# Two heads and one tile of keys per step, in place of one head and two tiles, in a 16-batch attention

## The chip, the cores and the metric

The program runs on one core of a Trainium2 chip. A core has five engines that work side by side, each with its own queue of instructions, kept in step by semaphores: TensorE (PE in the rows; its weight loads are PEld), VectorE (DVE), ScalarE (ACT), GpSimd (POOL), and SyncE (SP), which issues most transfers. The metric is the device time of one execution in microseconds (us), lower is better, as the median of repeated runs.

## The reference, cut to what matters

Two layers are computed, each a mixing stage and a feed-forward stage. The change is inside the second layer's attention:

```python
    def _L1_xattn_ref(query, key, value, Wq, bq, Wk, bk, Wv, bv, Wo, bo):   # (16, 256, 512) each
        q_in = query.transpose(0, 2, 1)
        ...
        q = _split_heads(jnp.einsum('bsf,of->bso', q_in, Wq) + bq)          # 16 heads of 16
        k = _split_heads(jnp.einsum('bsf,of->bso', k_in, Wk) + bk)
        v = _split_heads(jnp.einsum('bsf,of->bso', v_in, Wv) + bv)
        scores = jnp.einsum('bhqd,bhkd->bhqk', q, k) * scale                # 512 x 512 for each head
        attn = jax.nn.softmax(scores, axis=-1)
        out = jnp.einsum('bhqk,bhkd->bhqd', attn, v)
        ...
        out = jnp.einsum('bsf,of->bso', out, Wo) + bo
        return out.transpose(0, 2, 1)
    ...
    x = x + _L1_xattn_ref(_layernorm(x, axis=-1), ctx_2048, ctx_2048, L1_xattn_Wq, ...)
```

So for 16 sequences (batches) of 512 positions with 16 heads, a softmax over 512 keys for each query, weighted sums of values, and an output projection that is added to x.

## The kernel before

`program` runs the stages one after the other: the first layer's convolution-like attention, a quantized feed-forward, then `layer1_attention` (`softmax_attention`), which is what the change touches, and a mixture-of-experts stage.

`softmax_attention` works on one batch b at a time, and pipelines the next two beside it: while the exponentials and weighted sums of b are made, the row maxima of b+1 are found, and queries, keys and values of b+1 and b+2 are projected. Queries and keys are held as bf16 parts stacked into 96 rows (`qs`, `ks`, two slots of batches each).

A batch is 32 steps (`STEPS`). In a step TensorE does

- two *maxima matmuls* of batch b+1 (`chunk`, L1442): 128 queries by 512 keys of one head into `pm[0]` or `pm[1]`; VectorE reduces each to a row maximum (L1247), and the next but one waits for that;
- two *exponent matmuls* of batch b (`mixed`, L1476): 128 keys by 512 queries into one of the two halves of `pex[0]` or `pex[1]`, with three more rows that subtract the maxima. ScalarE then makes one exponential of 128 x 1024 (`step`, L1362) into `pT`; the exponent matmuls of step n wait for the exponential of step n-2;
- in every second step, a group of four *weighted sums* (`av`, L1459), one for each of four heads, 128 keys by 512 queries, float32, side by side in four strips of 32 columns of the array, into the accumulator `pav`.

Four heads are a group g (0 to 3), and `pav` gathers one group over the four tiles of keys. Then ScalarE copies it out (`o_out`, L1335) to `on[g % 2]`, GpSimd sends it to memory (task g, L1286), and the sums of the next group may start `pav` anew, once the copy is done (semaphore `o_out`). `pav` is single.

Before the change a step is one head and two tiles of keys; a *unit* (`u`, eight in a batch) is four heads and two tiles, four steps. Its sums come in two halves (`k` 0 and 1) one and three steps into the next unit. The copy of group g stands behind the exponential of step 12+8g, and the first sums of the next group at the end of step 13+8g. The second half of the last unit's sums is the task `l` at step 0 of the next batch, and the copy of group 3 the task `o` at step 1.

At a batch's end (`rows`) VectorE splits the maxima into three bf16 parts, TensorE transposes them (L1488), ScalarE copies them (L1369), and SyncE sends them in three transfers into three rows of `qs` (L1177); the first exponent matmul of the next batch waits for these (`mrow_in`).

The tasks of `SIDE` are hung on steps: v, q, k are projections (L1418, L1428) and a, Q, K what ScalarE (and for Q, K GpSimd) does with them; n normalizes x; d, t, s, u, r divide the sums by the denominators; y is the output projection (L1434) and w, p, e add it to x and gather its statistics; g sends the sums of a group. ScalarE, VectorE, GpSimd and TensorE each take their tasks in this order, and go on only when the semaphore at hand is there.

## Time and profile before

| | us |
|---|---|
| median of 3 runs (2856.67 to 2862.70) | 2857.91 |
| the profiled execution | 2862.31 |
| its span | 2860.5 |

| engine | busy us | share of the span |
|---|---|---|
| TensorE matmuls | 2350.9 | 82% |
| TensorE weight loads | 1122.0 | 39% |
| VectorE | 1761.0 | 62% |
| GpSimd | 1241.8 | 43% |
| ScalarE | 1176.8 | 41% |

The span is what lies between the first and the last instruction; the time of the same execution is 1.8 us longer. Busy shares are means over very different stages: what the attention is worth is read from its own stretch, 1060 to 2138 us. In the rows in order of time, one row merges instructions of the same kind that follow each other (x8 is eight). The weighted sums appear as eight matmuls for four calls (L1459). The end of a matmul is modelled, so its start is the safer number; the start of the next shows how long a group held the engine.

### The profile page before, as it was taken

The page shows a single profiled execution, that of the slowest core. Times are in us where ns is not written, and L with a number is a line of the kernel's source. Part 1 is how long each engine was busy: PE and PEld are TensorE (multiplying, and loading weights), DVE is VectorE, ACT ScalarE, POOL GpSimd, SP SyncE. Part 2 cuts the span into 40 slices and gives each one's busy share as a digit, 9 for nine tenths or more (in the row PEclk, how much of TensorE's full clock was granted, in tenths as well). Part 3 has the DMA queues.
Part 4 walks back from the last instruction along what each step waited for, and adds up shares of the span by engine and source line. Part 5 has one row for each costly group of instructions (what it writes and reads, how often), then busy time and mean ns, then how long its engine had stood idle before and what let it go on. Part 6 is the DMA issues. An engine that isn't in the chain of part 4 may idle for free. (4 is left out here: it accounts for less than half of the span.)

```text
span 2860.5 us, 38844 instructions
## 1 busy us (share of the span) xinstructions
PE 2350.9 (82%) x10792; PEld 1122.0 (39%) x10792; DVE 1761.0 (62%) x3764; ACT 1176.8 (41%) x1622; POOL 1241.8 (43%) x1737
## 2 busy tenths in 40 slices
PE   5898995688888689999999999999976666499992
PEld 4666664344444322222222222222213443355551
DVE  7899998566766576666666666666723343244441
ACT  5323523344444325555555555555562111133330
POOL 2777770344444313333333333333112777455552
PEclk9999997899999869999999999999997677799996
DMA  6433425991000264555555555555416642599997
GB/s 237 129 110 110 154 66 206 277 314 74 0 0 0 46 109 100 108 105 105 110 105 104 107 110 111 107 107 108 79 45 179 247 184 91 147 266 271 267 248 149
DMA packets 255873, 385.82 MB, mean 135 GB/s; under 512 B 36708, under 2 KB 144740, under 8 KB 253713
## 3 DMA queue, kind: packets, MB, share of 16 engines
q1 hardware_dynamic: 205520, 276.78, 38.2%
q0 software_dynamic: 50240, 107.80, 15.3%
q8 instruction: 40, 0.66, 0.1%
q14 instruction: 73, 0.59, 0.1%
HBM read 215.49 MB, written 202.10 MB: 146 GB/s over the span
## 5 line engine op out<-in xcount | busy, mean ns | idle before, releaser
L1247 DVE TENSOR_REDUCE att_mx<-att_pm 128x1 f32<-128x512 f32 x1024 | 645.0, 682 | 375.6 <-PE att_pm L1442 372.9
L1362 ACT ACTIVATE att_pT<-att_pex 128x1024 f32<-128x1024 f32 x512 | 524.4, 1031 | 431.9 <-PE att_pex L1476 430.1
L1442 PE MATMUL att_pm<-att_ks,att_qs 96*128 96x512 bf16 x1024 | 403.8, 395 | 43.7 <-DVE att_mx L1247 12.0
L1476 PE MATMUL att_pex<-att_qs,att_ks 99*128 99x512 bf16 x1024 | 384.7, 382 | 17.3 <-DMA att_qs<-att_mrow 15.7
L448 PE MATMUL ssm_y<-arena 128*128 128x288 f32 x1280 | 326.3, 412 | 37.9 <-DVEq L497 11.1
L1459 PE MATMUL att_pav<-att_pT,att_va 128*32 128x512 f32 x2048 | 273.4, 606 | 23.3 <-ACT att_on L1335 19.6
L1276 POOL TENSOR_TENSOR att_pad<-att_zero 128x1 f32<-128x1 f32 x112 | 21.5, 192 | 619.1 <-ACT att_on L1335 504.3
L448 PEld LDWEIGHTS ssm_y<-arena 128*128 128x128 f32 x1280 | 241.2, 192 | 122.8 <-POOL arena L391 27.8
L1442 PEld LDWEIGHTS att_pm<-att_ks,att_qs 96*128 96x128 bf16 x1024 | 99.5, 97 | 446.9 <-DVE att_mx L1247 381.9
L1575 POOL DMA_INDIRECT slot_rows<-route_xr,route_target x192 | 187.1, 975 | 99.3 <-issue 57.4
L900 ACT ACTIVATE ffn_th<-ffn_pg,ffn_cc 128x512 f32<-128x512 f32 x128 | 88.1, 689 | 245.0 <-PE ffn_pv L956 245.0
L782 DVE TENSOR_TENSOR ffn_hm<-ffn_th,ffn_pv 128x512 f32<-128x512 f32 x128 | 87.4, 683 | 120.9 <-ACT ffn_th L900 120.9
L956 PE MATMUL ffn_pg<-arena,ffn_xqT 128*128 128x512 bf16 x512 | 133.5, 384 | 27.1 <-PE ffn_po L977 16.9
L485 DVE TENSOR_REDUCE qT<-arena 128x1024 f32 (+1 forms) x128 | 152.3, 1190 | 0.0
L1320 POOL TENSOR_TENSOR att_prt<-att_qf,att_prt 128x512 bf16<-128x512 f32 x64 | 73.8, 1153 | 166.2 <-ACT att_prt L1355 166.1
L390 POOL TENSOR_TENSOR arena<-arena 128x512 f32<-128x512 f32 x128 | 133.2, 1041 | 19.2 <-ACT arena L351 17.4
L1476 PEld LDWEIGHTS att_pex<-att_qs,att_ks 99*128 99x128 bf16 x1024 | 98.4, 98 | 107.9 <-issue 46.8
L853 POOL TENSOR_TENSOR ffn_pad<-ffn_zero 128x1 f32<-128x1 f32 x128 | 24.9, 195 | 263.7 <-DVE ffn_sc L799 249.5
L1795 POOL DMA_INDIRECT out<-moe_y,moe_iy x64 | 98.9, 1545 | 89.6 <-DVE moe_y L1844 68.9
L956 PE MATMUL ffn_pv<-arena,ffn_xqT 128*128 128x512 bf16 x512 | 132.3, 381 | 0.0
L1795 POOL DMA_INDIRECT side_sum<-moe_y,moe_iy x64 | 98.7, 1543 | 70.2 <-DVE moe_y L1844 46.9
L977 PE MATMUL ffn_po<-arena,ffn_hqT 128*128 128x512 bf16 x512 | 117.2, 382 | 13.5 <-PE ffn_px L946 11.6
(253 smaller groups left out, 3880.1 us busy)
## 6 DMA issues: line engine op xcount, KB each, us to landing
slot_rows<-ffn_blank SPq DMA_DIRECT2D x8, 4616.0 KB, 45.7
moe_xg<-slot_rows SPq DMA_DIRECT2D x64, 577.0 KB, 6.6
qk_parts<-att_prt SPq DMA_DIRECT2D x64, 384.0 KB, 2.5
att_qs<-qk_parts SPq DMA_DIRECT2D x192, 128.0 KB, 4.4
att_ks<-qk_parts SPq DMA_DIRECT2D x192, 128.0 KB, 7.1
ssm_wf<-in_L_ffn_w_gv SPq DMA_DIRECT2D x16, 1024.0 KB, 7.1
weighted<-att_on POOLq DMA_DIRECT2D x64, 256.0 KB, 4.8
moe_wu<-in_L_ffn_w_up SPq DMA_DIRECT2D x48, 256.0 KB, 5.6
```

The costliest lines, as they stand in the source:

```text
L390: nc.gpsimd.tensor_tensor(o[:, :, 0:PAIRS - HALF].rearrange("p b (i d) -> p b i d", d=ND - 1), first, second, ALU.mult).then_inc(kv_done, 1)
L448: i = nc.tensor.matmul(py[lt][:, half * NBH:(half + 1) * NBH, 0:PAIRS], strip[:, s, (lt - mt) * P:(lt - mt + 1) * P], kv[:, s, mt, half * ...
L485: nc.vector.tensor_reduce(qT[:, lt, :, bass.ds(HD0 * h, HD0)], tm[:, :, 0:HD0, :], AX.X, ALU.add).then_inc(out_done, 1)
L956: i = nc.tensor.matmul(ps[j % 2][:, :], xqT[:, s, k, :], w1T[:, k, col:col + L], start=(k == 0), stop=(k == LT - 1))
L977: i = nc.tensor.matmul(po[:, :], hqT[:, s, k, :], w2T[:, k, :], start=(k == 0), stop=(k == HT - 1))
L1247: nc.vector.tensor_reduce(mx[:, c:c + 1], pm[c % 2][:, :], AX.X, ALU.max).then_inc(S["mx_out"], 1)
L1362: nc.scalar.activation(pT[:, u % 2, h, :, :], pex[h % 2][:, :, :], ACT.Exp, scale=SCALE).then_inc(S["ex_out"], 1)
L1442: nc.tensor.matmul(pm[c % 2][:, :], qs[0:KS, s, j, q * P:(q + 1) * P], ks[0:KS, s, j, :], start=True, stop=True).then_inc(S["mx_mm"], 1)
L1459: mm = nc.tensor.matmul(pav[32 * i:32 * i + 32, :], va[:, s, 2 * half + k, (GH * g + i) * VW:(GH * g + i) * VW + 32], pT[:, half, i, k, :] ...
L1476: mm = nc.tensor.matmul(pex[h % 2][:, k, :], ks[0:KS + PARTS, s, GH * (u // 2) + h, key * P:(key + 1) * P], qs[0:KS + PARTS, s, GH * (u // ...
L1575: nc.gpsimd.indirect_dma_start(out=rows[:, :], out_offset=bass.IndirectOffsetOnAxis(ap=target[:, g % XR, i, k:k + 1], axis=0), in_=xr[:, g ...
L1795: nc.gpsimd.indirect_dma_start(out=(acc, side)[e % 2][:, :], out_offset=bass.IndirectOffsetOnAxis(ap=iy[:, s, j:j + 1], axis=0), in_=y[:, ...
```

## The change

A step now takes two heads and one tile of keys: heads 4g + 2 pair and the next one, tile u % 4. A unit is four heads and one tile, two steps, sixteen in a batch. `pT` keeps two units, each half as large. The sums of a unit (`av(b, s, u)`) are one group of four matmuls, issued at the end of the following unit, at step 2u+3, and the last at step 31 after those of the unit before it; the task `l` is gone. Each group waits for the exponentials (`ex_out`), and signals `pT_free`; ScalarE waits for `pT_free` every second step. The copies of groups 0, 1 and 2 stand behind the exponentials of steps 9, 17 and 25, that of group 3 is a task of step 0, and its sending (`g3`) one of step 1.

```diff
-    U = 2 * NG
-    STEPS = GH * U
+    U = 4 * NG
+    STEPS = 2 * U
...
-    SIDE = {0: ("l0", "v0"), 1: ("o0", "a0"), 2: ("g3", "n0"), 3: ("v1",), 4: ("a1", "d0"), 5: ("q0",), 6: ("Q0",), 8: ("q1",),
+    SIDE = {0: ("o3", "v0"), 1: ("g3", "a0"), 2: ("n0",), 3: ("v1",), 4: ("a1", "d0"), 5: ("q0",), 6: ("Q0",), 8: ("q1",),
...
-        pT = st.sb("pT", [P, 2, GH, 2, L])
+        pT = st.sb("pT", [P, 2, GH, L])
...
             def o_out(b, g):
-                act.wait_ge(S["pT_free"], U * b + 2 * g + 4)
+                act.wait_ge(S["pT_free"], U * b + 4 * g + 6)
...
             def step(b, s, n):
-                u, h = n // GH, n % GH
+                u, pair = n // 2, n % 2
                 act.wait_ge(S["ex_mm"], STEPS * b + n + 1)
-                if h == 0:
+                if pair == 0:
                     act.wait_ge(S["pT_free"], U * b + u + 1)
-                nc.scalar.activation(pT[:, u % 2, h, :, :], pex[h % 2][:, :, :], ACT.Exp, scale=SCALE).then_inc(S["ex_out"], 1)
-                if h == 0 and u in (3, 5, 7):
-                    o_out(b, (u - 3) // 2)
+                nc.scalar.activation(pT[:, u % 2, 2 * pair:2 * pair + 2, :], pex[pair][:, :, :], ACT.Exp, scale=SCALE).then_inc(S["ex_out"], 1)
+                if n in (9, 17, 25):
+                    o_out(b, (n - 9) // 8)
...
-            def av(b, s, u, k):
-
-                g, half = u // 2, u % 2
-                if k == 0:
-                    pe.wait_ge(S["ex_out"], 2 + STEPS * b + GH * (u + 1))
-                if half == 0 and k == 0:
+            def av(b, s, u):
+
+                g, key_tile = u // 4, u % 4
+                pe.wait_ge(S["ex_out"], 2 + STEPS * b + 2 * (u + 1))
+                if key_tile == 0:
                     pe.wait_ge(S["o_out"], NG * b + g + 1)
...
                 for i in range(GH):
-                    mm = nc.tensor.matmul(pav[32 * i:32 * i + 32, :], va[:, s, 2 * half + k, (GH * g + i) * VW:(GH * g + i) * VW + 32],
-                                          pT[:, half, i, k, :], start=(half == 0 and k == 0), stop=(half == 1 and k == 1))
-                if k == 1:
-                    mm.then_inc(S["pT_free"], 1)
+                    mm = nc.tensor.matmul(pav[32 * i:32 * i + 32, :], va[:, s, key_tile, (GH * g + i) * VW:(GH * g + i) * VW + 32],
+                                          pT[:, u % 2, i, :], start=(key_tile == 0), stop=(key_tile == LT - 1))
+                mm.then_inc(S["pT_free"], 1)
...
-                    key = 2 * (u % 2) + k
-                    mm = nc.tensor.matmul(pex[h % 2][:, k, :], ks[0:KS + PARTS, s, GH * (u // 2) + h, key * P:(key + 1) * P],
-                                          qs[0:KS + PARTS, s, GH * (u // 2) + h, :], start=True, stop=True)
+                    head = GH * (u // 4) + 2 * pair + k
+                    mm = nc.tensor.matmul(pex[pair][:, k, :], ks[0:KS + PARTS, s, head, (u % 4) * P:(u % 4 + 1) * P],
+                                          qs[0:KS + PARTS, s, head, :], start=True, stop=True)
                 mm.then_inc(S["ex_mm"], 1)
-                if h % 2 == 1 and u > 0:
-                    av(b, s, u - 1, h // 2)
+                if pair == 1 and u > 0:
+                    av(b, s, u - 1)
                 if n == STEPS - 1:
-                    av(b, s, u, 0)
+                    av(b, s, u)
```

How the instructions stand, on the two engines that the prediction speaks of. First TensorE at the end of an even batch of the loop, before: the exponent matmuls of step 31 (`att_pex1`), the sums (`att_pav`), the transposes (`identb`), the projection v0, and the first maxima matmul (`att_pm0`) and exponent matmul of the next batch.

```order
L1476 MATMUL att_pex1<-att_qs,att_ks 128x512
L1459 MATMUL att_pav<-att_pT,att_va 32x512 x4
L1453 REGISTER_ALU
L1459 MATMUL att_pav<-att_pT,att_va 32x512 x4
L1405 REGISTER_ALU
L1488 MATMUL att_pmisc<-identb,att_mp 128x128 x2
L1459 MATMUL att_pav<-att_pT,att_va 32x512 x4
L1418 MATMUL att_pmisc<-WT,att_cx 128x256 x4
L1439 REGISTER_ALU
L1102 ISA
L1442 MATMUL att_pm0<-att_ks,att_qs 128x512
```

The same place after, with the line numbers of the new file (L1455 are the sums, L1483 the transposes, L1415 the projection).

```order
L1471 MATMUL att_pex1<-att_qs,att_ks 128x512
L1455 MATMUL att_pav<-att_pT,att_va 32x512 x4
L1449 REGISTER_ALU
L1455 MATMUL att_pav<-att_pT,att_va 32x512 x4
L1405 REGISTER_ALU
L1483 MATMUL att_pmisc<-identb,att_mp 128x128 x2
L1415 MATMUL att_pmisc<-WT,att_cx 128x256 x4
L1436 REGISTER_ALU
L1102 ISA
L1439 MATMUL att_pm0<-att_ks,att_qs 128x512
```

The group of sums that stood between the transposes and the projection is gone. It stands in step 3 of the batch, before a step without sums:

```order
L1442 MATMUL att_pm0<-att_ks,att_qs 128x512
L1474 REGISTER_ALU
L1476 MATMUL att_pex1<-att_qs,att_ks 128x512
L1102 REGISTER_ALU
L1442 MATMUL att_pm1<-att_ks,att_qs 128x512
L1476 MATMUL att_pex1<-att_qs,att_ks 128x512
```

and after, where what follows the last exponent matmul of step 3 is the sums of unit 0:

```order
L1439 MATMUL att_pm0<-att_ks,att_qs 128x512
L1469 REGISTER_ALU
L1471 MATMUL att_pex1<-att_qs,att_ks 128x512
L1102 REGISTER_ALU
L1439 MATMUL att_pm1<-att_ks,att_qs 128x512
L1471 MATMUL att_pex1<-att_qs,att_ks 128x512
L1451 REGISTER_ALU
L1455 MATMUL att_pav<-att_pT,att_va 32x512 x4
L1102 REGISTER_ALU
```

Then ScalarE, from the end of that batch to step 1 of the next, before: the maxima copy (`att_mrow`), exponential 0 (`att_pex0`), the copy of group 3 (`att_on`), the values.

```order
L1369 COPY att_mrow<-att_pmisc 128x256
L1362 ACTIVATE att_pT<-att_pex0 128x1024
L1335 COPY att_on<-att_pav 128x512
L1346 COPY att_va<-att_pmisc 128x16x16 x2
L1362 ACTIVATE att_pT<-att_pex1 128x1024
```

and after:

```order
L1369 COPY att_mrow<-att_pmisc 128x256
L1335 COPY att_on<-att_pav 128x512
L1362 ACTIVATE att_pT<-att_pex0 128x1024
L1346 COPY att_va<-att_pmisc 128x16x16 x2
L1362 ACTIVATE att_pT<-att_pex1 128x1024
```

The copy of group 3 has moved ahead of exponential 0. Last, ScalarE from step 8 to step 12 before, with two projections' activations (`att_qf`, `att_prt`) and the copy of group 0 behind the exponential of step 12:

```order
L1362 ACTIVATE att_pT<-att_pex0 128x1024
L1354 ACTIVATE att_qf<-att_pmisc,bq 128x512
L1355 ACTIVATE att_prt<-att_pmisc,bq 128x512
L1362 ACTIVATE att_pT<-att_pex1 128x1024
L1362 ACTIVATE att_pT<-att_pex0 128x1024
L1362 ACTIVATE att_pT<-att_pex1 128x1024
L1354 ACTIVATE att_qf<-att_pmisc,bk 128x512
L1355 ACTIVATE att_prt<-att_pmisc,bk 128x512
L1362 ACTIVATE att_pT<-att_pex0 128x1024
L1335 COPY att_on<-att_pav 128x512
```

and after, where it stands behind the exponential of step 9:

```order
L1362 ACTIVATE att_pT<-att_pex0 128x1024
L1354 ACTIVATE att_qf<-att_pmisc,bq 128x512
L1355 ACTIVATE att_prt<-att_pmisc,bq 128x512
L1362 ACTIVATE att_pT<-att_pex1 128x1024
L1335 COPY att_on<-att_pav 128x512
L1362 ACTIVATE att_pT<-att_pex0 128x1024
L1362 ACTIVATE att_pT<-att_pex1 128x1024
L1354 ACTIVATE att_qf<-att_pmisc,bk 128x512
L1355 ACTIVATE att_prt<-att_pmisc,bk 128x512
L1362 ACTIVATE att_pT<-att_pex0 128x1024
```

## Rows read from the trace of the kernel before

**Rows 1.** Stretches: busy us (instructions) by engine, clock, DMA share, GB/s.
```profile
1191.23:2027.03 835.80, 780.01 (x3580) 239.77 (x3577) 544.82 (x1008) 476.92 (x588) 278.94 (x360) 1.00 0.55 108
```

**Rows 2.** Waits of TensorE, 1060 to 2090: total us, times, longest us.
```profile
PE att_pav L1459 <- ACT att_on L1335: 16.1, 45, 0.4
...
PE att_pex L1476 <- DMA att_qs<-att_mrow: 12.9, 14, 1.3
```

**Rows 3.** TensorE in time: start, us, engine, line, operation [idle before <- releaser].
```profile
1288.61 1.06 PE L1459 MATMUL att_pav<-att_pT,att_va 128*32 128x512 f32 x8
...
1292.43 1.06 PE L1459 MATMUL att_pav<-att_pT,att_va 128*32 128x512 f32 x8 [0.45 <-ACT att_on L1335]
...
1321.18 1.06 PE L1459 MATMUL att_pav<-att_pT,att_va 128*32 128x512 f32 x8
...
1324.89 1.06 PE L1459 MATMUL att_pav<-att_pT,att_va 128*32 128x512 f32 x8 [0.33 <-ACT att_on L1335]
...
1328.20 2.25 PE L1459 MATMUL att_pav<-att_pT,att_va 128*32 128x512 f32 x16
```

**Rows 4.** ScalarE and one exponent matmul in time, same batch.
```profile
1284.95 2.19 ACT L1362 ACTIVATE att_pT<-att_pex 128x1024 f32<-128x1024 f32 x2
...
1289.83 0.38 PE L1476 MATMUL att_pex<-att_qs,att_ks 99*128 99x512 bf16 x1
...
1324.26 0.58 ACT L1335 COPY att_on<-att_pav 128x512 f32<-128x512 f32 x1
...
1328.31 1.02 ACT L1362 ACTIVATE att_pT<-att_pex 128x1024 f32<-128x1024 f32 x1 [0.31 <-PE att_pex L1476]
```

**Rows 5.** All engines in time at a batch boundary.
```profile
1260.89 0.28 PE L1488 MATMUL att_pmisc<-identb,att_mp 128*128 128x128 bf16 x2
...
1261.11 1.07 PE L1459 MATMUL att_pav<-att_pT,att_va 128*32 128x512 f32 x8
...
1261.29 0.37 ACT L1369 COPY att_mrow<-att_pmisc 128x256 bf16<-128x256 bf16 x1 [1.45 <-PE att_pmisc L1488]
...
1262.10 1.99 PE L1418 MATMUL att_pmisc<-WT,att_cx 128*128 128x256 f32 x8
...
1265.19 0.39 PE L1476 MATMUL att_pex<-att_qs,att_ks 99*128 99x512 bf16 x1 [0.87 <-DMA att_qs<-att_mrow]
```

**Rows 6.** TensorE in time, end of step 3 to the projection behind step 4.
```profile
1270.72 0.38 PE L1476 MATMUL att_pex<-att_qs,att_ks 99*128 99x512 bf16 x1
...
1271.23 0.39 PE L1442 MATMUL att_pm<-att_ks,att_qs 96*128 96x512 bf16 x1
...
1272.83 1.98 PE L1428 MATMUL att_pmisc<-att_xn,WT 128*128 128x512 f32 x4 [0.39 <-ACT att_va L1346]
```

**Rows 7.** A write of sums, bytes moved by windows, transposes, and last maxima transfer.
```profile
2095.70 0.56 POOL L1286 DMA_DIRECT2D weighted<-att_on  x1
...
2096.80:2097.00 0.20, 0.20 (x2) 0.00 (x0) 0.00 (x0) 0.20 (x1) 0.00 (x0) 0.50 0.89 348
...
2097.40:2097.60 0.20, 0.20 (x2) 0.11 (x2) 0.00 (x0) 0.07 (x1) 0.00 (x0) 0.50 0.44 164
...
1330.38 0.28 PE L1488 MATMUL att_pmisc<-identb,att_mp 128*128 128x128 bf16 x2
...
1333.60:1333.80 0.20, 0.20 (x3) 0.00 (x0) 0.00 (x0) 0.00 (x0) 0.00 (x0) 1.00 0.37 76
```

**Rows 8.** The last batch: in time, and clock by windows.
```profile
2093.34 1.04 PE L1476 MATMUL att_pex<-att_qs,att_ks 99*128 99x512 bf16 x4 [2.85 <-DMA att_qs<-att_mrow]
...
2094.00:2096.00 2.00, 1.32 (x4) 0.13 (x2) 0.00 (x0) 2.00 (x3) 0.43 (x2) 0.63 0.00 0
...
2099.58 1.92 PE L1459 MATMUL att_pav<-att_pT,att_va 128*32 128x512 f32 x8
...
2100.00:2102.00 2.00, 2.00 (x11) 0.31 (x4) 0.00 (x0) 0.71 (x1) 0.35 (x1) 0.66 0.58 138
...
2111.49 3.90 ACT L1362 ACTIVATE att_pT<-att_pex 128x1024 f32<-128x1024 f32 x4 [0.85 <-PE att_pex L1476]
```

More of the change, by code:

```diff
@@ L1050, in softmax_attention @@
     PIECES = ("q0", "Q0", "k0", "K0", "q1", "Q1", "k1", "K1")
-    SIDE = {0: ("l0", "v0"), 1: ("o0", "a0"), 2: ("g3", "n0"), 3: ("v1",), 4: ("a1", "d0"), 5: ("q0",), 6: ("Q0",), 8: ("q1",),
+    SIDE = {0: ("o3", "v0"), 1: ("g3", "a0"), 2: ("n0",), 3: ("v1",), 4: ("a1", "d0"), 5: ("q0",), 6: ("Q0",), 8: ("q1",),
             9: ("Q1", "t0"), 10: ("s0",), 11: ("k0",), 12: ("K0",), 13: ("u0",), 14: ("k1", "g0"), 15: ("K1",), 18: ("r0",), 20: ("y0",),
             21: ("w0", "g1"), 22: ("p0",), 23: ("y1", "e0"), 24: ("w1",), 25: ("p1",), 26: ("e1",), 29: ("g2",)}
-    BATCH = {"l0": -1, "o": -1, "g3": -1, "d": -1, "t": -1, "s": -1, "u": -1, "r": -1, "y": -1, "w": -1, "p": -1, "e": -1, "g": 0, "v": 1, "a": 1,
+    BATCH = {"o": -1, "g3": -1, "d": -1, "t": -1, "s": -1, "u": -1, "r": -1, "y": -1, "w": -1, "p": -1, "e": -1, "g": 0, "v": 1, "a": 1,
              "n": 2, "q": 2, "k": 2, "Q": 2, "K": 2}
@@ L1407, in task @@
             def task(b, s, kind, j):
-                if kind == "l":
-                    av(b, s, U - 1, 1)
-                    return
                 if kind not in "vqky":
@@ L1458, in av @@
                 for i in range(GH):
-                    mm = nc.tensor.matmul(pav[32 * i:32 * i + 32, :], va[:, s, 2 * half + k, (GH * g + i) * VW:(GH * g + i) * VW + 32],
-                                          pT[:, half, i, k, :], start=(half == 0 and k == 0), stop=(half == 1 and k == 1))
-                if k == 1:
-                    mm.then_inc(S["pT_free"], 1)
+                    mm = nc.tensor.matmul(pav[32 * i:32 * i + 32, :], va[:, s, key_tile, (GH * g + i) * VW:(GH * g + i) * VW + 32],
+                                          pT[:, u % 2, i, :], start=(key_tile == 0), stop=(key_tile == LT - 1))
+                mm.then_inc(S["pT_free"], 1)
             def mixed(b, s, n, more):
-                u, h = n // GH, n % GH
+                u, pair = n // 2, n % 2
                 if type(b) is int and (b, n) == (0, 0):
```

## The prediction

> **What bounds the kernel now.** I read the stretches first. The attention of layer 1 runs from 1060 us to 2138 us of the span, sixteen batches of one sequence each. In the stretch of its twelve steady batches, 2 to 13 [rows 1], TensorE is busy 780 of 836 us, VectorE 545, ScalarE 477, at a granted clock of 1.00: TensorE is the engine whose idle time counts. Next, what it waits for [rows 2]: over batches 0 to 14 the largest entry is the weighted sums (L1459) waiting for ScalarE's copy of the accumulator (L1335), 16.1 us in 45 waits, three in each of 15 batches; then the first exponent matmul of a batch, waiting for the transferred row maxima, 12.9 us in 14 waits, 1.3 us at most.
>
> Third, TensorE in order of time [rows 3]. From one group of weighted sums to the next (two steps: four maxima matmuls, four exponent matmuls, one group) is a cycle. 1324.89 to 1328.20 is 3.31 us, without a wait for the copy; 1321.18 to 1324.89 has one and is 3.71; 1288.61 to 1292.43 is 3.82. A copy therefore costs 0.40 us of cycle where the row notes 0.33 of waiting, and 0.51 where it notes 0.45. The wait is there because before.py reads the accumulator out after the first exponential of a unit, and TensorE wants to overwrite it one step later: ScalarE starts the copy at 1324.26 [rows 4], it takes 0.58, and the sums that overwrite come at 1324.89, 0.05 after its end.
>
> **The order of the sums and the copies.** In the new order a unit is four heads by one tile of keys, complete after two steps, and its sums are issued at step 2u+3. The four sums of a group thus end at step 8g+9, the copy stands behind that step's exponential, and the next sums come at step 8g+11: two steps instead of one. Take the odd step of a cycle as it runs now. The sums start 0.11 us before the exponential of their own step (1328.20 [rows 3], 1328.31 [rows 4]) and take 1.0, the exponential 1.02, so the copy can begin about 1.1 us after the sums start and ends at about 1.7. The next sums stand 3.31 us behind: 1.6 us to spare. The one copy that meets other ScalarE work is that of group 0, in step 9, behind the two activations of a projection. There exponentials 9 and 10 run from 1284.95 to 1287.14 [rows 4]; with the copy between them the second ends 0.5 later, 1287.6. Exponent matmul 12, which needs it, runs at 1289.83 [rows 4]. Gain for a copy: the mean wait, 16.1/45 = 0.36 [rows 2], and the 0.06 by which the two cycles above exceed their waits: 0.42, so 1.27 for a batch and 19.0 over 15 batches. Bounds: 16.1 (the waits alone [rows 2]) and 19.0, or nothing if another wait steps in (below).
>
> **The sums that leave the batch boundary.** Before, the last group of sums of a batch (task l) stands behind the transposes of the maxima, in the time in which the maxima travel. At 1260.89 the transposes, 1261.11 the sums, 1.0 us, 1262.10 the projection, and the first exponent matmul only at 1265.19, 0.87 idle [rows 5]. That start is set by the transposes, ScalarE's copy (1261.29) and the transfer, none of which is moved. So taking the sums away gains nothing there; TensorE's idle time grows by 0.4 here, as the projection may start once the maxima copy is out (1261.29 + 0.37 = 1261.66), and nowhere by more than the 1.0 that leaves. The same 1.0 us now stands in step 3. What lies there [rows 6]: step 3 ends at 1270.94 (its last matmul begins at 1270.72 and the next may follow 0.22 later), step 4 starts at 1271.23, held up by VectorE's reductions, and the projection behind step 4 starts at 1272.83 after 0.39 of waiting for ScalarE's copy of the values. With the sums inserted from 1271.03 to 1272.03 the reductions are out of the way, step 4 takes 4 x 0.22 and ends at 1272.91. 0.08 us late, and a little for the issue: I take 0.15. Bounds 0 and 1.0 (nothing of it covered). 15 x 0.15 = 2.3 us lost.
>
> **The end of a batch.** The sums of the last two units both stand in step 31, and the last waits for the last exponential, before and now; the number of groups there is the same. Nothing changes.
>
> **The copy of group 3 and its transfer.** It moves from behind exponential 0 of the next batch to ahead of it, right behind the maxima copy, so at 1261.66. ScalarE has nothing else to do there, as its next exponential needs the matmuls of 1265. But GpSimd then sends the sums to memory while the maxima travel. GpSimd's issue follows the copy's end by 0.2 (1262.45), and the bytes of such a transfer move from 1.1 to 1.9 us after its issue (issue 2095.70, bytes from 2096.8 [rows 7]; four windows of 0.2 us hold them, the first and the last stand there): 1263.55 to 1264.35. The last of the three maxima transfers moved 3.2 to 3.4 us after the transposes (1333.6, transposes 1330.38 [rows 7]), so 1264.1 to 1264.3 here. They meet, and the exponent matmul waits for the loser. No row shows the two together. Bounds: 0, and 0.85, the whole write first. The maxima come in its last quarter, so I take 0.2: 15 boundaries, 3.0 us lost. The Trainium skill (DMA: Bandwidth & Descriptors, the paragraph on arbitration) says that each DMA engine takes turns between its queues but empties a whole packet, of many descriptors, before it turns; by that rule the upper bound is the value, and the loss 12.8 instead of 3.0.
>
> **More waits in the code.** Each group of sums now has its own wait for the exponentials, every second one was without before. Groups with and without one stand at the same 3.31 us [rows 3], and the exponent matmuls of the same step have waited for the same exponential: nothing. ScalarE's wait for a free half of pT comes every two steps instead of four, for sums that stand ahead of the exponent matmuls it waits for anyway: nothing. Exponentials, matmuls and reductions keep number and shape.
>
> **The last batch** has no maxima matmuls and goes by ScalarE and TensorE together. The second exponential behind each of its three copies starts late, as TensorE was held: 0.85 us of idle ScalarE [rows 8]. With two steps of room I count 0.65 of it back for each, 2.0. The last group of sums no longer stands between the last exponential's sums and the final copy: 1.0 back. In its steps 0 to 5 the clock is at 0.50 (1.2 GHz), where a group of sums takes 1.92 (2099.58 [rows 8]), so the one moved to step 3 costs up to that; I take 1.0. Together 2.0 gained.
>
> **Sum.** -19.0 + 2.3 + 3.0 - 2.0 = -15.7 us. The profiled execution took 2862.3 us (its span 2860.5 and 1.8 around it), 4.4 above the median of 2857.9; the change is taken off the median: 2842 us. With both unknown costs at their ends it is 2857.9 - 21 = 2837, or 2857.9 + 15 x (1.0 + 0.85 - 1.27) - 2.0 = 2865.
>
> **Rivals.**
> *The write of the sums goes first.* As forecast, but each boundary pays 0.85. 15 x (0.85 + 0.15 - 1.27) = -4.0, less 2.0: 2852. For it: the two transfers are due within the same microsecond. Against: only the third transfer has to wait, and by the rows the write is three quarters over by then. It is the packet rule of the Trainium skill cited above. Chance 0.12.
> *The wait is moved, not removed.* The copy now needs sums of the same step, and ScalarE stands on it in front of exponential 8g+10; if that made TensorE wait as long at step 12, 20 or 28, the 19.0 would be gone: 2857.9 + 2.3 + 3.0 - 2.0 = 2861, no change. For it: ScalarE takes work in order and the projection's activations are near. Against: 1.6 us and 2.2 us to spare above. Chance 0.09.
> *The clock falls at the boundaries: slower.* TensorE's idle time ahead of a batch's first exponent matmul is 0.87 in [rows 5] and 1.3 at most [rows 2], and the clock stays at 1.00 [rows 1]. At the last boundary it is 2.85 [rows 8], and the clock goes to 0.50: 0.63 as a mean over 2094 to 2096 puts the fall at 2094.5, 0.66 over 2100 to 2102 the rise at 2101.4, 6.9 us. The change lengthens the common gap to some 1.3 us and the longest to at most 1.3 + 1.0 = 2.3. If that sufficed, each of 14 boundaries would lose up to half of 6.9: 14 x 3.4 = 48 us, 2842 + 48 = 2890. It decides somewhere between a gap of 1.3, where the clock stays, and one of 2.85, where it falls; most gaps stay by the first. Chance 0.07.
>
> **Chances.** The forecast holds 0.72, its own range 2836 to 2849. Less than 0.2% (5.7 us) either way can't be told from no change, so faster means under 2852.2. That holds the forecast and half of the first rival, and a little of the rest: 0.79. Within 0.2%: the other half and the second rival, 0.13. Slower: the clock and the far end of the unknown costs, 0.08. The range of 8 in 10 is 2833 to 2855.
>
> **What would show it.** Right: no wait of the sums for the copy of the accumulator in batches 0 to 14, cycles of 3.31 throughout (and a further 1.8 where a projection stands), the first sums of a batch between steps 3 and 4, the projection behind step 4 at most 0.2 later against the transposes, and 68.6 us from transposes to transposes in place of 1330.38 - 1260.89 = 69.5. The first exponent matmul at 4.3 us after the transposes, or up to 0.85 later if the write goes first. Wrong: a granted clock under 1.00 behind a boundary; a new wait for exponentials at steps 12, 20, 28; or sums in step 3 followed by a later projection.

## The result, and the profile after

The changed kernel takes 2846.50 us (median of 5 runs, 2841.51 to 2850.71), the kernel before, on the same chip, 2862.70 (5 runs, 2856.67 to 2866.05). The ratio is 0.9952, with a 95% interval of 0.9937 to 0.9967: faster by some half per cent. The same pair measured a second time, with more runs (7 and 12), gave 2853.61 and 2860.58, ratio 0.9971, 0.9958 to 0.9983. The forecast was 2842, its own range 2836 to 2849; the first median lies in it, the second, 7.0 us under its own kernel before, above it. The profiled execution took 2850.71, span 2848.6; that of before 2862.31, span 2860.5.

The page of the changed kernel, its span, its engines and the three groups of instructions that matter (busy us, mean ns of one, idle time before them and what ended most of it):

```profile
span 2848.6 us, 39002 instructions
...
PE 2343.0 (82%) x10792; PEld 1124.0 (39%) x10792; DVE 1761.5 (62%) x3764; ACT 1184.9 (42%) x1622; POOL 1241.2 (44%) x1737
...
L1362 ACT ACTIVATE att_pT<-att_pex 128x1024 f32<-128x1024 f32 x512 | 523.1, 1028 | 412.8 <-PE att_pex L1471 412.6
...
L1471 PE MATMUL att_pex<-att_qs,att_ks 99*128 99x512 bf16 x1024 | 387.0, 385 | 31.9 <-DMA att_qs<-att_mrow 31.1
...
L1455 PE MATMUL att_pav<-att_pT,att_va 128*32 128x512 f32 x2048 | 274.1, 607 | 2.4 <-ACT att_pT L1362 0.6
```

Shapes, counts and durations of the matmuls and exponentials are what they were. The weighted sums (L1455 now) no longer wait for ScalarE's copy, and the exponent matmuls (L1471) wait for the maxima 31.1 us in all. TensorE's waits over the stretch of [rows 2]:

```profile
PE att_pex L1471 <- DMA att_qs<-att_mrow: 31.1, 15, 4.3
...
PE att_pex L1471 <- ACT att_pT L1362: 0.3, 1, 0.3
```

Against [rows 2] the 16.1 us in 45 waits for the copy are gone, and the wait for the maxima has grown (this total holds 15 waits, the one into the last batch among them; [rows 2] has 14). Part of what the new place of the copies gave, the batch boundaries took: that is the story of this case. In stretches, the twelve batches that answer to [rows 1], then three single batches from transposes to transposes:

```profile
1184.09:2012.92 828.83, 775.30 (x3580) 243.47 (x3577) 545.19 (x1008) 483.80 (x588) 278.11 (x360) 0.99 0.57 108
...
1184.09:1254.33 70.24, 65.74 (x302) 21.01 (x299) 45.43 (x84) 40.35 (x49) 23.18 (x30) 0.98 0.55 107
1254.33:1322.79 68.46, 64.24 (x303) 20.07 (x299) 45.43 (x84) 40.25 (x49) 23.18 (x30) 1.00 0.56 110
...
1736.72:1807.32 70.60, 65.75 (x302) 20.96 (x299) 45.42 (x84) 40.45 (x49) 23.18 (x30) 0.98 0.55 106
```

Twelve batches went from 835.8 to 828.8 us. The middle row is the batch that was forecast at 68.6. The two around it are longer, at a granted clock of 0.98; over the twelve it is 0.99, where [rows 1] had 1.00. Of batches 1 to 13, ten keep the full clock: eight take 68.5 to 68.7, two 69.1. TensorE in time within an undisturbed batch (its first exponent matmul, the sums in step 3 and the projection behind step 4, then two groups of sums without a projection between them), and, at the top, the place at which the clock fell:

```profile
1189.07 0.39 PE L1471 MATMUL att_pex<-att_qs,att_ks 99*128 99x512 bf16 x1 [1.95 <-DMA att_qs<-att_mrow]
...
1190.68 0.38 PE L1471 MATMUL att_pex<-att_qs,att_ks 99*128 99x512 bf16 x1
...
1191.44 0.63 PE L1471 MATMUL att_pex<-att_qs,att_ks 99*128 99x512 bf16 x1
...
1192.72 2.79 PE L1415 MATMUL att_pmisc<-WT,att_cx 128*128 128x256 f32 x8
...
1604.46 0.39 PE L1471 MATMUL att_pex<-att_qs,att_ks 99*128 99x512 bf16 x1 [2.23 <-DMA att_qs<-att_mrow]
...
1610.19 1.07 PE L1455 MATMUL att_pav<-att_pT,att_va 128*32 128x512 f32 x8
...
1612.07 1.90 PE L1425 MATMUL att_pmisc<-att_xn,WT 128*128 128x512 f32 x4
...
1627.76 1.06 PE L1455 MATMUL att_pav<-att_pT,att_va 128*32 128x512 f32 x8
...
1631.07 1.07 PE L1455 MATMUL att_pav<-att_pT,att_va 128*32 128x512 f32 x8
```

The last two rows are 3.31 us apart with no bracket: the cycle of [rows 3] without its wait, over a place where a copy used to cost 0.40 to 0.51. The sums of step 3 stand at 1610.19, and the projection behind step 4 starts without waiting, 7.61 us after the first exponent matmul; before it was 7.64 (1272.83 [rows 6] less 1265.19 [rows 5]). The top rows are the other thing: two exponent matmuls of 0.38, then 0.63, and a projection of 2.79 where 1.89 to 1.99 is usual. The granted clock there, in windows of 2 us (the columns of [rows 1]):

```profile
1188.00:1190.00 2.00, 0.93 (x5) 0.41 (x5) 0.29 (x1) 0.00 (x0) 1.11 (x3) 1.00 0.29 85
1190.00:1192.00 2.00, 1.87 (x7) 0.54 (x6) 2.00 (x5) 1.99 (x4) 0.84 (x2) 0.78 1.16 160
1192.00:1194.00 2.00, 2.00 (x7) 1.37 (x5) 1.70 (x4) 1.52 (x2) 0.00 (x0) 0.50 1.16 162
1194.00:1196.00 2.00, 2.00 (x9) 1.35 (x8) 0.24 (x1) 0.00 (x0) 0.00 (x0) 0.87 1.00 205
```

From 1.00 to 0.50 (2.4 to 1.2 GHz) and back: the means are short of full speed by 0.22, 0.50 and 0.13 of 2 us each, 1.7 us, so 3.4 us at half clock. TensorE had idled 1.95 us before 1189.07, worked again for two microseconds, and only then fell.

The boundary at 1322.79, all engines, shows what [rows 5] shows of one before:

```profile
1322.79 0.29 PE L1483 MATMUL att_pmisc<-identb,att_mp 128*128 128x128 bf16 x2
...
1323.19 0.37 ACT L1369 COPY att_mrow<-att_pmisc 128x256 bf16<-128x256 bf16 x1 [1.45 <-PE att_pmisc L1483]
...
1323.63 1.76 SPq L1177 DMA_DIRECT2D att_qs<-att_mrow  x3
...
1323.74 0.59 ACT L1335 COPY att_on<-att_pav 128x512 f32<-128x512 f32 x1 [0.18 <-issue]
...
1324.54 0.56 POOL L1286 DMA_DIRECT2D weighted<-att_on  x1
...
1327.73 0.39 PE L1471 MATMUL att_pex<-att_qs,att_ks 99*128 99x512 bf16 x1 [1.83 <-DMA att_qs<-att_mrow]
```

The maxima copy still starts 0.4 us after the transposes, but the first exponent matmul comes 4.94 us after them. At the same boundary before (transposes at 1330.38 [rows 7]) it was 4.42. GpSimd issues the write 1.75 us after the transposes, while the maxima travel. The packets of the two queues in windows of 0.2 us (packets, MB, share of the 16 DMA engines); q1 carries the maxima of SyncE, q0 GpSimd's write. The six windows are 1325.4:1325.6, 1325.6:1325.8 (two rows), 1325.8:1326.0, 1326.0:1326.2, 1326.2:1326.4 (two rows) and 1326.4:1326.6 (two rows):

```profile
q1 hardware_dynamic: 78, 0.02, 41.1%
...
q0 software_dynamic: 14, 0.06, 76.0%
q1 hardware_dynamic: 2, 0.00, 0.8%
...
q0 software_dynamic: 18, 0.07, 94.7%
...
q0 software_dynamic: 21, 0.09, 114.8%
...
q0 software_dynamic: 17, 0.05, 68.5%
q1 hardware_dynamic: 8, 0.00, 7.1%
...
q1 hardware_dynamic: 69, 0.01, 38.4%
q0 software_dynamic: 10, 0.00, 2.5%
```

The first row is the end of the second of the three transfers. From 1325.8 to 1326.2 no packet of the maxima moves while the write fills all the engines; the last transfer follows as the write ends, 3.4 to 3.8 us after the transposes, where in [rows 7] it was 3.2 to 3.4. It is late by 0.3, and the exponent matmul by 0.5. (The pause is not all the write's doing: in the kernel before, too, 0.4 us lie between the second and the third transfer.)

Six of the fourteen boundaries look like this. The other eight, that of [rows 5] among them (now at 1254.33), do not: there GpSimd issues the write 1.48 us after the transposes, and its bytes begin ahead of the second transfer of the maxima. The packets of the two queues in 1257.1:1257.3 and 1257.3:1257.5:

```profile
q0 software_dynamic: 16, 0.07, 91.8%
q1 hardware_dynamic: 17, 0.00, 9.5%
...
q0 software_dynamic: 16, 0.07, 90.9%
q1 hardware_dynamic: 20, 0.01, 11.2%
```

They move side by side, about one small packet for each large one. So the second transfer is stretched over the write, and the third runs on behind it. The exponent matmul comes 4.70 us after the transposes, 4.30 in [rows 5]. Over all fourteen boundaries the delay is 0.5 in the mean, 0.55 in the eight and 0.45 in the six.

Three boundaries are longer for a second reason. At 1599.13 (exponent matmul 5.34 after the transposes) the windows 1602.8:1603.0 and 1603.2:1603.4 hold

```profile
q14 instruction: 1, 0.01, 9.7%
...
q1 hardware_dynamic: 5, 0.00, 2.5%
```

and between them nothing moves: the last packets of the maxima come 0.4 us behind the others, and a packet of instructions moves ahead of them. The kernel before has three such boundaries as well (4.75 to 5.06 us). In the twelve profiles of this case there are 30, and each has such a packet beside it; that the one holds up the other is likely by this, but no run sets it apart.

**Where the time went.** The attention is taken from its first transposes to the last pair of output projections: 1099.5 us before, 1088.2 after, 11.3 less. Cut at the transposes (T), the first exponent matmul (E) and the projection behind step 4 (Q) of each batch, and set beside the forecast's terms, cut the same way:

| part | forecast | measured |
|---|---|---|
| Q to T, batches 0 to 13 (the copies of groups 0 to 2) | -17.8 | -19.1 |
| E to Q, batches 0 to 13, undisturbed part (the sums in step 3) | +2.1 | -0.1 |
| E to Q, the clock falls of three batches | 0 | +4.4 |
| E to T, batch 14 (both) | -1.1 | -0.5 |
| T to E, batches 1 to 14 (the write beside the maxima) | +2.8 | +7.1 |
| T to E, batch 0 | 0 | -0.2 |
| the last batch | -1.8 | -2.8 |
| sum | -15.8 | -11.2 |

What lies outside the attention is untouched by the change, and yet differs: in the twelve profiles of this case the part ahead of the first transposes took 1045.7 to 1056.8 us, and the part behind the last projections 700.3 to 710.0. So below, kernels are compared by their attention in the profile as well as by the ratio.

### The profile page after: what moved, and what is told of

The parts are those of the page before. It is cut to its first block and busy times, and to the rows that moved or that the text cites. A ratio compares the mean times of both kernels' runs of the same rounds, so it can differ in the third digit from the quotient of the medians.

```text
span 2848.6 us, 39002 instructions
## 1 busy us (share of the span) xinstructions
PE 2343.0 (82%) x10792; PEld 1124.0 (39%) x10792; DVE 1761.5 (62%) x3764; ACT 1184.9 (42%) x1622; POOL 1241.2 (44%) x1737
## 3 DMA queue, kind: packets, MB, share of 16 engines
q0 software_dynamic: 50240, 107.80, 15.7%
## 5 line engine op out<-in xcount | busy, mean ns | idle before, releaser
L1471 PE MATMUL att_pex<-att_qs,att_ks 99*128 99x512 bf16 x1024 | 387.0, 385 | 31.9 <-DMA att_qs<-att_mrow 31.1
L1455 PE MATMUL att_pav<-att_pT,att_va 128*32 128x512 f32 x2048 | 274.1, 607 | 2.4 <-ACT att_pT L1362 0.6
L485 DVE TENSOR_REDUCE qT<-arena 128x1024 f32 (+1 forms) x128 | 152.2, 1190 | 0.0
L1471 PEld LDWEIGHTS att_pex<-att_qs,att_ks 99*128 99x128 bf16 x1024 | 98.9, 98 | 123.6 <-issue 54.5
L390 POOL TENSOR_TENSOR arena<-arena 128x512 f32<-128x512 f32 x128 | 133.3, 1041 | 17.8 <-ACT arena L351 16.1
```

The source lines that it names most:

```text
L390: nc.gpsimd.tensor_tensor(o[:, :, 0:PAIRS - HALF].rearrange("p b (i d) -> p b i d", d=ND - 1), first, second, ALU.mult).then_inc(kv_done, 1)
L485: nc.vector.tensor_reduce(qT[:, lt, :, bass.ds(HD0 * h, HD0)], tm[:, :, 0:HD0, :], AX.X, ALU.add).then_inc(out_done, 1)
L1455: mm = nc.tensor.matmul(pav[32 * i:32 * i + 32, :], va[:, s, key_tile, (GH * g + i) * VW:(GH * g + i) * VW + 32], pT[:, u % 2, i, :], star ...
L1471: mm = nc.tensor.matmul(pex[pair][:, k, :], ks[0:KS + PARTS, s, head, (u % 4) * P:(u % 4 + 1) * P], qs[0:KS + PARTS, s, head, :], start=Tr ...
```

## The experiments

All edits are to the changed kernel. In the numbers, "gap" is TensorE's recorded idle time ahead of a batch's first exponent matmul, and "a fall" a batch in which the clock goes to 0.50 behind it (batches 1 to 14; into the last batch it falls in every profile).

**The copy and its write moved back behind exponential 0.** Only these tasks move.

```diff
-    SIDE = {0: ("o3", "v0"), 1: ("g3", "a0"), 2: ("n0",), ...
+    SIDE = {0: ("v0",), 1: ("o3", "a0"), 2: ("g3", "n0"), ...
```

> The changed kernel with the copy of group 3 and its write put back where they were (copy a task of step 1, behind exponential 0; write one of step 2). Theory A (the write of group 3 collides with the transfer of the maxima): the first exponent matmul stands 4.3 to 4.5 us after the transposes again, in place of 4.7 to 5.3, the undisturbed period falls from 68.5 to about 68.0, and the gap ahead of that matmul from 1.7-2.3 to 1.2-1.9 us, so fewer falls of the clock (0 to 1 in place of 3 in a profile). About 7 us faster than the changed kernel. Theory B (the later start comes from taking the sums out of the boundary, or from the engines' waits): the first exponent matmul stays at 4.7 or more, no gain.

Measured: 2834.24 us, ratio 0.9902 (0.9875 to 0.9928). The first exponent matmul comes 4.48 us after the transposes in the mean, before the change 4.46, in the changed kernel 4.97; gaps are 1.19 to 1.95, with one fall (behind a gap of 1.64). The attention takes 1079.5, 8.7 less than the changed kernel: 6.9 of it at the fourteen boundaries, some 3 in two falls fewer, and 1.5 given back elsewhere by the copy behind exponential 0 (7.73 from the first exponent matmul to the projection in place of 7.61, in batches 2 to 13). The 0.5 a boundary comes from the copy or its write. Which of the two, the next run tells.

**The copy stays early, the write waits.** GpSimd sends group 3 only when the first exponent matmuls of the next batch are done, which is when the maxima have landed.

```diff
+                    if j == NG - 1 and not (type(b) is int and b == B - 1):
+                        pool.wait_ge(S["ex_mm"], STEPS * (b + 1) + 1)
```

> The changed kernel, the copy of group 3 left at step 0, but GpSimd sends it only once the first exponent matmuls of the next batch are done. Theory A (the write collides with the maxima): as the copy put back, first exponent matmul 4.3 to 4.5 us after the transposes, about 7 us faster than the changed kernel. If the copy itself on ScalarE were what delays the maxima, this run would stay at 4.7 or more while putting the copy back would not.

Measured: 2832.14 us, ratio 0.9909 (0.9876 to 0.9942). All engines at a boundary of this run:

```profile
1588.42 0.28 PE L1485 MATMUL att_pmisc<-identb,att_mp 128*128 128x128 bf16 x2
...
1589.33 0.59 ACT L1337 COPY att_on<-att_pav 128x512 f32<-128x512 f32 x1
...
1592.86 0.39 PE L1473 MATMUL att_pex<-att_qs,att_ks 99*128 99x512 bf16 x1 [1.33 <-DMA att_qs<-att_mrow]
...
1593.90 0.56 POOL L1288 DMA_DIRECT2D weighted<-att_on  x1
```

The copy starts 0.91 us after the transposes, as in the changed kernel (0.95), and the exponent matmul 4.44 after them. The mean is 4.46. So the copy is harmless and the write is the cause, the whole of the 0.5. Waits of TensorE over 1060 to 2090:

```profile
PE att_pex L1473 <- DMA att_qs<-att_mrow: 23.5, 15, 3.9
```

7.6 less than the 31.1 above. Gaps are 1.40 in the mean, and none of the 14 batches has a fall, though the longest gap is 2.18. Attention 1076.0, 12.2 less: 7.6 for the write, 4.4 for the three falls.

**The gap filled with work.** Five matmuls whose output is overwritten stand ahead of TensorE's wait for the maxima. They add to the computation and change nothing of it.

```diff
+                        if more:
+                            for _ in range(FILL):
+                                nc.tensor.matmul(pm[1][:, :], qs[0:KS, 1 - s, 0, 0:P], ks[0:KS, 1 - s, 0, :], start=True, stop=True)
```

> The changed kernel with five more matmuls of 96x128 by 96x512 after the first maxima matmul of each batch, into the maxima's second buffer before it is used (their output is overwritten): 1.1 us of TensorE work inside the gap. Clock theory (the falls of the clock come from the longer gap): no window in batches 1 to 14 under 1.00, periods of 68.5 to 69.1 throughout, no 70.0 to 70.6, about 5 us faster than the changed kernel, with the first exponent matmul where it is (4.7 to 5.3). Rival (the falls have nothing to do with the gap): still 2 to 4 falls, and no gain.

Measured: 2842.44 us, ratio 0.9929 (0.9901 to 0.9957). The write still collides (4.97 from transposes to exponent matmul), the gaps go down to 1.22 at most, and no batch has a fall. Attention 1085.3, 2.9 less: 4.4 for the falls, and 1.8 paid back in batch 0, where the clock is at 0.50 and the five matmuls are not hidden (6.39 instead of 4.53). The changed kernel has seven falls in the 28 boundaries of its two profiles, the kernels with five filling matmuls, this one and the one further down, none in 28. So the falls hang on TensorE's idleness at the boundary, and cost what the table above says.

**The copies one step later.** They stand behind exponentials 10, 18 and 26, which leaves one step of room, as before the change, though at other steps of the batch.

```diff
-                if n in (9, 17, 25):
-                    o_out(b, (n - 9) // 8)
+                if n in (10, 18, 26):
+                    o_out(b, (n - 10) // 8)
```

> The changed kernel with the copies of groups 0, 1 and 2 behind the exponentials of steps 10, 18 and 26 in place of 9, 17 and 25, one step ahead of the sums that overwrite, as in the kernel before. If the gain came from the removed wait for the copy, the waits of the sums for the copy return, 0.33 to 0.5 each, the periods grow by 1.2 to 1.4 us to about 69.8, and the kernel is 17 to 20 us slower than the changed one, slightly slower than the one before. If the gain came from something else, periods stay at 68.5.

Measured: 2864.47 us, ratio 1.0013 (0.9999 to 1.0027): the gain is gone. TensorE's waits over 1060 to 2090, then two groups of sums in time, the second waiting:

```profile
PE att_pav L1455 <- ACT att_on L1335: 7.0, 19, 0.6
```

```profile
1649.15 1.06 PE L1455 MATMUL att_pav<-att_pT,att_va 128*32 128x512 f32 x8
...
1652.96 1.06 PE L1455 MATMUL att_pav<-att_pT,att_va 128*32 128x512 f32 x8 [0.44 <-ACT att_on L1335]
```

The wait for the copy is back, and a cycle with it takes 3.81 instead of 3.31. But only one of the three copies of a batch pays so much. Group 0's costs nothing, since a projection lies between steps 10 and 11 and covers it, and the cycle with group 2's takes 3.71 (without a wait noted in its row) where it takes 3.62 in the changed kernel. So undisturbed batches are 0.6 us longer, not 1.2 to 1.4: 69.1 to 69.3, or 69.7 where the boundary is a long one. The attention takes 18.6 us more than in the changed kernel: 8.4 from the projection to the next transposes, where the copies stand, 1.1 in batch 14 and 3.2 in the last, and 5.4 in the parts with the falls of the clock, of which there are 7 in 14 batches, four more. That a copy costs TensorE time when its second step of room is taken is shown. The size of the whole gain is not: under half of the loss here is the wait, and the copies stand beside other work than they did before the change.

**The sums put back behind the transposes.** Task `l` returns, and copy and write stand behind exponential 0.

```diff
-    SIDE = {0: ("o3", "v0"), 1: ("g3", "a0"), 2: ("n0",), ...
+    SIDE = {0: ("l0", "v0"), 1: ("o3", "a0"), 2: ("g3", "n0"), ...
...
+                if kind == "l":
+                    av(b, s, U - 1)
+                    return
...
-                if n == STEPS - 1:
-                    av(b, s, u)
```

> The copy-back kernel (copy of group 3 at step 1, write at step 2) with the last unit's sums moved from step 31 to behind the transposes, a task of step 0, ahead of the projection. Clock theory: the sums fill 1.0 us of the gap, which goes back to 0.8 to 1.3 us, and no fall of the clock is left. Besides, the transposes no longer stand behind the wait for the last exponential and a group of sums; the maxima's parts are ready about 0.3 us ahead of where the transposes start now, so the period falls from 68.1-68.2 to 67.7-67.9. In all about 5 us faster than the copy-back kernel, some 2828. Rival: the transposes wait for VectorE's parts anyway and the period stays at 68.1.

Measured: 2834.62 us, ratio 0.9902 (0.9886 to 0.9918). Attention 1073.7, the shortest of all; median period 68.04 (67.7 to 67.9 expected), gaps 0.81 in the mean and 1.39 at most, no fall. TensorE in time at a boundary:

```profile
1590.90 0.28 PE L1484 MATMUL att_pmisc<-identb,att_mp 128*128 128x128 bf16 x2 [0.94 <-DVEq L1259]
...
1591.47 1.06 PE L1458 MATMUL att_pav<-att_pT,att_va 128*32 128x512 f32 x8 [0.28 <-issue]
```

The idle time has not gone; half of it has moved. With one group of sums less ahead of them, the transposes now stand waiting 0.94 for VectorE's parts of the maxima, which those sums covered in the changed kernel. There are two idle spells of 0.9 and 0.8 us in place of one of 1.9, and the clock stays at 1.00 behind all 14 boundaries. Against the first run of this section, which has its copy in the same place, undisturbed batches are 0.15 shorter (68.02 against 68.17), and the one fall there (batch of 70.03) is missing here. The time is the same as that run's 2834.24, where 5 us less was expected: the 5.8 us by which the attention of the profiled execution is shorter do not show in it.

**All together.** Sums behind the transposes, copy at step 0, and the write waiting: the edits above joined.

```diff
-    SIDE = {0: ("o3", "v0"), 1: ("g3", "a0"), 2: ("n0",), ...
+    SIDE = {0: ("l0", "o3", "v0"), 1: ("g3", "a0"), 2: ("n0",), ...
```

> The last unit's sums behind the transposes as before this run, the copy of group 3 a task of step 0 behind them, and its write held until the first exponent matmuls of the next batch. Both theories: first exponent matmul 4.2 to 4.4 us after the transposes, gap 0.8 to 1.3, no fall of the clock, period 67.7 to 67.9: the same as the kernel with the copy at step 1 within 2 us, as the copy itself is on no path.

Measured: 2834.19 us, ratio 0.9911 (0.9899 to 0.9924). Attention 1073.8, median period 67.92. The two don't add: once the write is out of the way, where the copy stands does not matter. One batch had a long boundary (5.18 to the exponent matmul, gap 1.76) and a fall: 69.87.

**The changed kernel again, unaltered,** to see whether falls keep to places.

> The changed kernel unaltered, for a second profile and more times beside the others. Clock theory: some boundaries fall again, at other places (2 to 5 of 14), the rest of the periods at 68.5 and 69.1. If the three falls of the first profile belonged to fixed batches, they fall at the same three batches. Time 2843 to 2848.

Measured: 2853.61 us, ratio 0.9971 (0.9958 to 0.9983). Attention 1088.5, the first profile's 1088.2 again. But the falls are four, and in other batches (those beginning at 1115.15, 1321.66, 1598.26 and 1874.36, behind gaps of 2.03, 2.29, 1.67 and 2.24; in the first profile 1184.09, 1529.09, 1736.72). The program does not fix where they come. Its seven times lie in two groups, 2840 to 2846 and 2853 to 2854, with the median above the 2843 to 2848 that were expected; the profile is of the fastest, and what divides them is not known.

**The write waits, and the gap is filled.** The second and third edits together.

> The changed kernel with both mends: the write of group 3 held until the next batch's first exponent matmuls, and five more matmuls (output overwritten) in the gap. First exponent matmul 4.3 to 4.5 us after the transposes, gap 0.1 to 0.4, no fall of the clock, every period from 68.0 to 68.6. By the two theories together the best of the kernels with the sums left in step 31: 2828 to 2833, as the write-waits kernel or up to 2 us faster, since that one has at most a rare fall. A fall in this one would refute the gap as the cause.

Measured: 2829.28 us, ratio 0.9887 (0.9871 to 0.9904), the best of all by the median, and clear of the changed kernel's interval. In time at a boundary, with the filling as L1472:

```profile
1865.72 0.28 PE L1489 MATMUL att_pmisc<-identb,att_mp 128*128 128x128 bf16 x2
...
1868.67 1.24 PE L1472 MATMUL att_pm<-att_ks,att_qs 96*128 96x512 bf16 x5
1870.10 0.39 PE L1477 MATMUL att_pex<-att_qs,att_ks 99*128 99x512 bf16 x1 [0.18 <-DMA att_qs<-att_mrow]
```

The exponent matmul comes 4.38 after the transposes, with 0.18 of idle time. The longest gap of 14 is 0.82, there is no fall, and the median period is 68.12, the same as with the waiting write alone, which had no fall either: attention 1075.8 there and 1076.0 here. The filling is an insurance that cost nothing but batch 0. Against the two runs without filling (2832.14, 2834.62) the medians differ by less than their intervals can tell.

**Filled by two.** The same with `FILL` = 2, on the changed kernel, to set the gap between the two cases.

> The changed kernel with two more matmuls in the gap in place of five: 0.44 us, so gaps of 1.25 to 1.85 where the changed kernel has 1.65 to 2.3. If a gap of 1.6 or more is needed for a fall (falls so far at 1.64 to 2.29, none at 1.27 or less), falls are left only at the longer gaps, 0 to 2 of 14; periods otherwise 68.5 and 69.1. If any additional gap over that of the kernel before were enough, 3 or more falls.

Measured: 2845.15 us, ratio 0.9939 (0.9922 to 0.9956). The gaps fall in two sets: 11 of 1.21 to 1.34, and three of 1.74, 1.75 and 1.81. Exactly these three batches have a fall (70.20 and 70.49 in place of 68.5, and the short batch 14 at 64.02). Attention 1086.5.

**The kernel before again, unaltered.**

> The kernel before, unaltered, for a second profile. Clock theory: no window of batches 1 to 14 under 1.00, as in the first profile, gaps up to 1.3 us, and the attention from the first transposes to the last projection within 0.5 us of 1099.5, while the stages ahead of it and behind it may differ by 5 us each.

Measured: 2855.31 us, span 2853.6, attention 1103.0 where 1099.5 was expected. The difference is one batch:

```profile
1183.01:1256.08 73.07, 67.77 (x302) 21.61 (x299) 45.51 (x84) 39.85 (x49) 23.34 (x30) 0.95 0.55 103
1256.08:1325.60 69.52, 64.99 (x303) 20.01 (x299) 45.42 (x84) 39.74 (x49) 23.24 (x30) 1.00 0.53 108
```

It starts with a gap of 1.74, the only one over 1.23 in that profile, and it has a fall: 0.50 from 1190 to 1196 in windows of 2 us. So the falls are no property of the new order. Before the change long gaps were rare (none in the first profile), after it they are the rule.

Taken over all twelve profiles, 14 boundaries each: 114 gaps were of 1.43 us or less, with no fall behind any; 54 were of 1.64 or more, with a fall behind 20. Gaps of up to 2.29 passed without. In all twenty the clock fell 0.2 to 2.1 us after the work had resumed. The length of the gap alone does not decide, and what else does stays open.

## Why the prediction was right, and where its steps were off

The forecast of 2842 stands beside 2846.5, inside its own range, and the sign and the likeliest case held. The closeness is partly luck: by the profile, where the attention is measured against itself, 11.3 us came of 15.7, and the second pair of measurements is 7.0 apart. The 4.4 us that are missing in the profile are a sum of steps that were off in both directions.

*The copies.* This term held. The wait of the sums is gone in batches 0 to 14, the cycles are 3.31, and -19.1 over the 42 copies of batches 0 to 13 is 0.45 a copy, where 0.42 was worked out. That the wait would only be moved (second rival) did not come: ScalarE's new wait for the sums cost TensorE nothing at steps 12, 20 and 28. That the room matters is shown by the run with the copies one step later, which loses 0.6 us a batch of the 1.37 won here; how much of the rest is the room and how much the new place among the other work is not shown.

*The sums in step 3.* The term was too dear: 0.15 a batch against 0.0, since the projection behind step 4, which used to wait 0.39 [rows 6], starts unheld. One batch came near its upper bound of 1.0: batch 14 has no projection there and paid 0.7, which the prediction did not look at.

*The write beside the maxima.* This is the step that was mis-sized. The mechanism was named, its place and its moment too (bytes of the write from 1.1 us after its issue; due 2.7 to 3.5 after the transposes, seen from 2.6 or from 2.9), but 0.2 was taken for it, and it was 0.50 a boundary, 7.1 instead of 2.8. The argument was that only the third transfer has to wait, and that the write is three quarters over when it comes. Only the third waits in six boundaries of fourteen, but there the write begins 2.9 us after the transposes, so it is under half over when the third is due, and the third comes as it ends. In the other eight the second transfer met the write too, which the prediction did not look at. The first rival, the whole write first at 0.85, fits neither kind: in the eight the two queues take turns, and in the six the last transfer had been due 0.4 before the write's end. The Trainium skill (DMA: Bandwidth & Descriptors, the paragraph on arbitration) has each engine empty a packet of one queue before it turns to the next. The rows at 1257.1 agree with that if a packet is what the trace counts as one: 16 write packets of 4096 bytes in each window (64 to a write), and 17 and 20 of the maxima between them. So the rule did not mean what the prediction made of it, the whole write ahead of the maxima. Why the third transfer comes behind the write in the six boundaries, no row here shows.

*The clock.* The prediction gave the rival 0.07, as fourteen falls at up to 3.4 us or none. Neither came: three or four falls in 14 batches, 1.5 us each, 4.4 in all. Its reasoning on the gaps was right in size (2.3 at most forecast, 2.26 seen) but not in number. It had most gaps near 1.3; they were 1.40 in the mean with the write held back, and with the mis-sized write added 1.9, and the fill runs show that this idle time is what brings the falls. The price was read from the last boundary [rows 8], where the clock stays down 6.9 us behind a gap of 2.85; here it stays down 3.4. One fall in the kernel before, again unaltered, was as long as that (6.8 us, from the windows' means), and its batch 3.6 longer, 2.8 of it behind the exponent matmul. "A granted clock under 1.00 behind a boundary" was put down as a sign that would make the prediction wrong; it appeared, in a minority of batches.

*The last batch.* -2.8 against -1.8, in spite of the collision in it: in the forecast's direction and 1.0 better.

*The numbers that follow from these.* "68.6 from transposes to transposes" was 68.5 to 68.7 in eight undisturbed batches and 69.1 in two, but by two errors that cancel, in step 3 and at the boundary. "The first exponent matmul at 4.3" was 5.0 in the mean. And the median of the kernel before moved too: 2862.7 in this comparison, where the forecast was taken off 2857.9. With that base it would have been 2847.

## What to carry to other kernels

A copy that is moved earlier also moves what follows it: its write was launched into the transfers that TensorE waited for, and the fix, once seen, was one wait that holds the unhurried write behind the hurried transfer (12 us of attention, as much as the change itself). Work that stands in the shadow of a wait is not free to take away, even when the wait ends at the same time: it kept TensorE's idle spells short, and where they grew to 1.6 us and more the clock fell behind a third of them. Count for each task that you take out of a gap how long the gap becomes, and look for the granted clock of each batch, not of the stage.

## What the runs showed of the hardware that was not expected

TensorE's clock can fall after the idle time is over: at 1189.07 work had resumed behind a gap of 1.95 us, and the matmuls became slow at 1191.1. It went to 0.50 for 3.4 us, which cost the batch 1.5; other gaps of the same length in the same execution had none of it, and a second execution had its falls elsewhere. Where a write of 256 KB was under way when 16 KB of maxima came, the two queues took turns, about one packet of 256 bytes for one of 4096, and the small transfer was stretched over the large one; where the write began between two small transfers, the next of these moved only as the write ended. Either cost the waiting matmul some 0.5 us. And the stages that no edit touched differed by up to 11 us between the twelve profiles, as much as the whole change is worth, so that a difference of this size is read from the stretch that was changed.
